# 128-deep local scores and values, and front masks of two 64-wide triangles, in a one-core attention and feed-forward kernel

**Trace summary.** One profiled execution on the slowest core, in us unless ns is written; L12 is line 12 of the kernel. 1 busy time (PEld: TensorE's weight loads), 2 busy tenths in 40 slices (PEclk: granted clock), 3 DMA queues, 4 the chain that ended last, 5 costly groups with the idle time before them and its releaser, 6 DMA issues.

```text
span 437.8 us, 12067 instructions
## 1 busy us (share of the span) xinstructions
PE 356.9 (82%) x5005; PEld 236.8 (54%) x5005; DVE 272.3 (62%) x714; ACT 225.0 (51%) x583; POOL 149.6 (34%) x214
## 2 busy tenths in 40 slices
PE   3237799689798898989999999799999878878564
PEld 2124455456664675566566666566755645645333
DVE  2717207549678347867958956856866677654741
ACT  2310343264475348547647873578498476472421
POOL 4130124140451225136413540362460473332313
PEclk9755659599899958989999999779899999899665
DMA  6360062065000615001500150000000000000000
GB/s 180 95 126 0 4 146 72 19 141 86 4 3 3 146 40 108 1 7 36 106 10 18 46 97 4 3 1 3 18 1 1 15 3 1 15 12 3 13 13 12
DMA packets 33114, 17.67 MB, mean 40 GB/s; under 512 B 1874, under 2 KB 32914, under 8 KB 33060
## 3 DMA queue, kind: packets, MB, share of 16 engines
q1 hardware_dynamic: 32772, 16.78, 17.1%
q10 hardware_dynamic: 288, 0.13, 0.1%
HBM read 9.37 MB, written 7.34 MB: 38 GB/s over the span
## 4 chain that ended last, share of the span: by engine, by line
PE 53%; DVE 17%; ACT 12%; issue 7%; POOL 5%; DMA 3%; SPq 2%; DVEq 0%; POOLq 0%; ACTq 0%
PE fb L879 5%; DVE bmax L1371 4%; PE ffb L1011 4%; PE lb L960 4%; PE fb L797 3%; PE ffb L989 3%; PE ffb L993 3%; PE fb L836 3%; PE lb L946 3%; PE fb L867 3%; DMA Kf<-scr_f 3%; PE ffb L1005 2%; PE fb L838 2%; PE fb L869 2%; PE lb L780 2%
## 5 line engine op out<-in xcount | busy, mean ns | idle before, releaser
L1371 DVE TENSOR_REDUCE bmax<-fb 128x3 f32<-128x384 f32 x128 | 66.7, 548 | 27.9 <-PE fb L839 27.3
L1100 ACT ACTIVATE prob<-fb 128x384 f32<-128x384 f32 x128 | 59.5, 492 | 28.9 <-PE fb L870 28.3
L1270 POOL TENSOR_TENSOR fa__w<-fa__w,fa__c 128x704 f32<-128x704 f32 (+1 forms) x10 | 13.7, 1374 | 81.3 <-DVE fa__w L1500 81.3
L836 PE MATMUL fb<-Kf,Qf 48*128 48x256 bf16 x128 | 32.8, 301 | 10.4 <-DVE bmax L1371 4.9
L838 PE MATMUL fb<-maskb 64*128 64x256 bf16 x128 | 32.9, 301 | 0.0
L867 PE MATMUL fb<-Qf,Kf 51*128 51x256 bf16 x128 | 30.6, 298 | 1.2 <-ACT prob L1100 1.0
L879 PE MATMUL fb<-prob,Vf 128*32 128x128 f32 (+1 forms) x512 | 30.0, 356 | 1.1 <-ACT prob L1100 1.0
L869 PE MATMUL fb<-maskb 64*128 64x256 bf16 x128 | 30.3, 294 | 0.0
L960 PE MATMUL lb<-Vl,probT 32*32 32x9 f32 x2048 | 21.7, 175 | 7.0 <-issue 4.6
L836 PEld LDWEIGHTS fb<-Kf,Qf 48*128 48x128 bf16 x128 | 10.8, 95 | 27.9 <-DVE bmax L1371 16.5
L837 PE MATMUL fb<-Kf,Qf 48*128 48x128 bf16 x128 | 25.9, 235 | 0.0
(11 more groups left out here) (202 smaller groups left out, 939.4 us busy)
## 6 DMA issues: line engine op xcount, KB each, us to landing
scr_f<-partsf SPq DMA_DIRECT2D x16, 192.0 KB, 2.4
Qf<-scr_f SPq DMA_DIRECT2D x16, 192.0 KB, 3.8
Kf<-scr_f SPq DMA_DIRECT2D x16, 192.0 KB, 5.0
scr_f<-partsf SPq DMA_DIRECT2D x16, 128.0 KB, 1.9
...
```

The source lines that it names most:

```text
L836: pe.matmul(S[:, 128:384], Qf[k, g, 128:256], Kf[k, g, 0:256], start=True, stop=True, skip_group_check=True)
L1100: act.activation(prob[:, slot % 8, :], S[:, 0:384], ACT.Exp).then_inc(f.s_exp, 1)
L1270: pool.tensor_tensor(w.w[:, cols], w.w[:, cols], w.c[:, cols], ALU.subtract).then_inc(w.s_hdif, t1 - t0)
L1371: dve.tensor_reduce(bmax[:, h, 1:4], fb[:, h % 2, 0:384].rearrange("p (n k) -> p n k", k=P), AX.X, ALU.max).then_inc(bmax_done, 1)
```

**Starting point.**

| | value |
|---|---|
| time, median of three runs | 444.45 us |
| the profiled execution's own time | 439.61 us |
| its span | 437.8 us |
| mean granted TensorE clock | 0.858 |
| TensorE busy | 356.9 us (82%) |
| VectorE busy | 272.3 us (62%) |
| ScalarE busy | 225.0 us (51%) |
| GpSimd busy | 149.6 us (34%) |
| TensorE busy, 165 to 220 us | 50.38 of 55 us |
| TensorE busy, 220 to 275 us | 53.21 of 55 us |
| TensorE busy, 385 to 438 us | 32.98 of 53 us |
| memset of one Vf tile on GpSimd (128 x 1024 f32) | 0.95 us |

**Task.**

```python
x = x + attn_a(layernorm(x), Wq, Wk, Wv, Wo)      # rope, causal over 256 tokens, softmax, Wo
x = x + ffn(layernorm(x), w_gate, w_up, w_down)   # fp4_linear: operands quantized in blocks of 16
x = x + attn_b(layernorm(x), w_qkv, ln_w, w_proj)
x = x + ffn(layernorm(x), w_gate, w_up, w_down)

# attn_b, the local attention
qkv = einsum('bglc,cd->bgld', x.reshape(B, ng, 32, C), w_qkv)
q, k, v = split(qkv, 3)
q, k = rmsnorm(q, ln_w), rmsnorm(k, ln_w)          # each over 128, then 16 heads of 8
att = einsum('bghqd,bghkd->bghqk', q, k) / sqrt(8)
att = where(tril(32, 32), att, -max); att = softmax(att)
y = einsum('bghqk,bghkd->bghqd', att, v)
return einsum('btc,cd->btd', y.reshape(B, T, C), w_proj)
```

**Patch.** In the front, each of the two mask products of a head covers two blocks of 64 columns (before, one covered two of 128 and one two of 64); the quarter of a diagonal block that is masked throughout comes from two more rows in the stacks Qf and Kf, loaded once as constants. In the local attention the layer norm's scale is applied to the input already; the query is scaled before its transpose; value projection, scores and values are laid out so that the contraction runs over all 128 rows: Kd, Qd and Vd hold zeros outside their head or quarter, scores take 8 products of a batch instead of 32, values 32 instead of 128, the value projection 32 narrow ones instead of 2. Maximum, its subtraction and the exponential of the two token tiles are steps of their own. The order table TIMES is new throughout and its entries are left out here.

```diff
@@ -39,7 +39,9 @@
 NSTACK = HD * NC
-KROWS = NSTACK + 3
+MROWS = NSTACK + 2
+KROWS = MROWS + 3
 VW = 32
...
@@ -456,14 +458,17 @@
 upper = np.where(half[None, :] < half[:, None], NEG, 0.0)
-full = np.full((64, 64), NEG)
-halves = np.concatenate([eye[0:64], eye[64:128], lower, full, full, upper], 1)
+halves = np.concatenate([eye[0:64], eye[64:128], lower, upper], 1)
+tok = np.arange(SEQ)
+q_rows = [tok // 64 == 0, tok // 64 == 2]
+k_rows = [np.where(tok // 64 == 1, NEG, 0.0), np.where(tok // 64 == 3, NEG, 0.0)] + 3 * [np.ones(SEQ)]
 local = np.where(np.arange(LS)[None, :] > (r % LS)[:, None], NEG, 0.0)
...
     "rope": np.stack([cos, cos, sin, sin], 1).astype(np.float32),
-    "ident": np.concatenate([eye, (r[:, None] % LS // HD == np.arange(4)[None, :])], 1).astype(np.float32),
+    "ident": np.concatenate([eye, r[:, None] % LS // HD == np.arange(4)[None, :], r[:, None] // LS == np.arange(4)[None, :]], 1).astype(np.float32),
     "masks": bf16_bits(np.concatenate([eye, np.tile(halves, (2, 1)), np.tile(local, (1, 8))], 1)),
-    "ones": bf16_bits(np.ones((3, PAIRS * SEQ))),
+    "ones": bf16_bits(np.tile(np.stack(q_rows + k_rows), (1, PAIRS))),
 }
...
@@ -492,17 +497,18 @@
-identhm = sb("identhm", [P, P + 4])
-identf, hm = identhm[:, 0:P], identhm[:, P:P + 4]
+identhm = sb("identhm", [P, P + 8])
+identf, hm, quarter = identhm[:, 0:P], identhm[:, P:P + 4], identhm[:, P + 4:P + 8]
 half = sb("half", [P, 4])
...
 ropet = sb("ropet", [P, 4, SEQ])
-maskb = sb("maskb", [P, 5 * P + 8 * LS], BF16)
+maskb = sb("maskb", [P, 4 * P + 8 * LS], BF16)
 identb = maskb[:, 0:P]
 eye_lo, eye_hi = maskb[:, P:2 * P], maskb[:, 2 * P:3 * P]
-m_qk, m_kq = maskb[:, 3 * P:4 * P], maskb[:, 4 * P:5 * P]
-mask_loc = maskb[:, 5 * P:5 * P + 8 * LS]
+m_qk, m_kq = maskb[:, 3 * P:3 * P + 64], maskb[:, 3 * P + 64:4 * P]
+mask_loc = maskb[:, 4 * P:4 * P + 8 * LS]
 wst = sb("wst", [P, 4, D])
...
@@ -547,17 +553,18 @@
 rsl = sb("rsl", [P, 2, T])
+shl = sb("shl", [P, T])
 rql = sb("rql", [P, 2, 4])
-evl = sb("evl", [P, T])
 xnl = sb("xnl", [P, T, D])
...
 qkn = sb("qkn", [P, 2, T, D])
-qTl = sb("qTl", [P, SEQ])
-Kd = sb("Kd", [P, 4, SEQ])
-Vl = sb("Vl", [P, T, H, VL])
-nmaxl = sb("nmaxl", [P, 32])
+Kd = sb("Kd", [P, T * NWIN, GROUPS, LS])
+Qd = sb("Qd", [P, T * NWIN, 4, LS])
+Vd = sb("Vd", [P, T * NWIN, GROUPS, 4, VL])
+nmaxl = sb("nmaxl", [P, T, NWIN * GROUPS])
 probl = sb("probl", [P, T, 4, P])
...
@@ -700,7 +707,8 @@
     for r in range(2):
-        sp.dma_start(Kfs[i][64 * r + NSTACK:64 * r + KROWS, :, :].rearrange("p g t -> p (g t)"), ones.bitcast(BF16)).then_inc(k_loaded, 16)
+        sp.dma_start(Kfs[i][64 * r + NSTACK:64 * r + KROWS, :, :].rearrange("p g t -> p (g t)"), ones.bitcast(BF16)[2:7, :]).then_inc(k_loaded, 16)
+        sp.dma_start(Qfs[i][64 * r + NSTACK:64 * r + MROWS, :, :].rearrange("p g t -> p (g t)"), ones.bitcast(BF16)[0:2, :]).then_inc(k_loaded, 16)
 sp.dma_start(res(1), batch(x, 1)).then_inc(x_loaded[1], 16)
...
@@ -737,7 +745,7 @@
 for r in range(2):
-    row = 64 * r + NSTACK
+    row = 64 * r + MROWS
     sp.dma_start(Qfs[b % RING][row:row + 3, :, :], nmTf[r * 3 * PAIRS:(r + 1) * 3 * PAIRS, :]).then_inc(f_nm_loaded, 16)
...
@@ -826,17 +834,17 @@
     if b == 0:
-        pe.wait_ge(k_loaded, 16 * (1 + 2 * RING))
+        pe.wait_ge(k_loaded, 16 * (1 + 4 * RING))
 if h >= 2:
...
 S = fb[:, r, :]
-k = slice(64 * r, 64 * r + NSTACK)
+k = slice(64 * r, 64 * r + MROWS)
 half_ = slice(64 * r, 64 * r + 64)
...
 pe.matmul(S[:, 0:128], Qf[k, g, 0:128], Kf[k, g, 0:128], start=False, stop=True, skip_group_check=True)
-pe.matmul(ends(S, 0, 128), eye_lo[half_, :], twice(m_qk[half_, :]), start=False, stop=True, skip_group_check=True)
-mm = pe.matmul(ends(S, 64, 64), eye_hi[half_, :], twice(m_qk[half_, 0:64]), start=False, stop=True, skip_group_check=True)
+pe.matmul(ends(S, 0, 64), eye_lo[half_, :], twice(m_qk[half_, :]), start=False, stop=True, skip_group_check=True)
+mm = pe.matmul(ends(S, 64, 64), eye_hi[half_, :], twice(m_qk[half_, :]), start=False, stop=True, skip_group_check=True)
 mm.then_inc(f.s_sc_ps, 1)
...
@@ -866,8 +874,8 @@
 pe.matmul(S[:, 0:128], Kf[k, g, 128:256], Qf[k, g, 128:256], start=False, stop=True, skip_group_check=True)
-pe.matmul(two(S[:, 0:256], 0, 128), eye_hi[half_, :], twice(m_kq[half_, :]), start=False, stop=True, skip_group_check=True)
-mm = pe.matmul(two(S[:, 0:256], 0, 64), eye_lo[half_, :], twice(m_kq[half_, 64:128]), start=False, stop=True, skip_group_check=True)
+pe.matmul(two(S[:, 0:256], 64, 64), eye_hi[half_, :], twice(m_kq[half_, :]), start=False, stop=True, skip_group_check=True)
+mm = pe.matmul(two(S[:, 0:256], 0, 64), eye_lo[half_, :], twice(m_kq[half_, :]), start=False, stop=True, skip_group_check=True)
 mm.then_inc(f_st_ps, 1)
...
@@ -909,8 +917,12 @@
 mm.then_inc(l.s_qkv_ps, 1)
-for t in range(T):
-    mm = pe.matmul(lb[:, 1, SEQ + t * D:SEQ + (t + 1) * D], xnTl[:, t * P:(t + 1) * P], wqkvb[:, 2 * D:3 * D], start=True, stop=True)
+wv = wqkvb[:, 2 * D:3 * D].rearrange("p (g j d) -> p j g d", j=4, d=HD)
+for w in range(T * NWIN):
+    for j in range(4):
+        mm = pe.matmul(lb[j * LS:(j + 1) * LS, 1, SEQ + w * LS:SEQ + (w + 1) * LS], xnTl[:, w * LS:(w + 1) * LS], wv[:, j, :, :],
+                       start=True, stop=True, skip_group_check=True)
 mm.then_inc(l.s_qkv_ps, 1)
...
@@ -921,44 +933,29 @@
 yield
-pe.wait_ge(l_kd, b + 1)
-for i in range(2):
-    pe.matmul(lb[:, i, :], identb, mask_loc.unsqueeze(1).to_broadcast([P, 2, T * P]), start=True, stop=True, skip_group_check=True)
-for gg in range(2):
-    c0 = gg * T * P
-    if gg:
-        mm.then_inc(l_half, 1)
-        yield
-        pe.wait_ge(l_half, b + 1)
-    for t in range(T):
-        for n in range(NWIN):
-            k0 = t * P + n * LS
-            for i in range(2):
-                g = 2 * gg + i
-                rows = slice(32 * g, 32 * g + 32)
-                mm = pe.matmul(lb[n * LS:(n + 1) * LS, i, c0 + t * P:c0 + (t + 1) * P], qTl[rows, k0:k0 + LS],
-                               Kd[rows, :, k0:k0 + LS], start=False, stop=True, skip_group_check=True)
-mm.then_inc(l.s_sc_ps, 1)
-yield
-pe.wait_ge(l.s_nmax, b + 1)
-for i in range(2):
-    mm = pe.matmul(lb[:, i, :], identf, nmaxl[:, 16 * i:16 * i + 16].unsqueeze(2).to_broadcast([P, 16, LS]),
-                   start=False, stop=True, skip_group_check=True)
-mm.then_inc(l_mx_ps, 1)
-yield
+pe.wait_ge(l_qd, b + 1)
...
         yield
-    else:
-        pe.wait_ge(l.s_exp, T * (b + 1))
+    pe.matmul(lb[:, t, :], identb, mask_loc.unsqueeze(1).to_broadcast([P, 2, T * P]), start=True, stop=True, skip_group_check=True)
+    for n in range(NWIN):
+        w = t * NWIN + n
+        mm = pe.matmul(lb[:, t, n * P:(n + 1) * P], Qd[:, w, :, :].rearrange("p j q -> p (j q)"), Kd[:, w, :, :].rearrange("p g k -> p (g k)"),
+                       start=False, stop=True, skip_group_check=True)
+    mm.then_inc(l.s_sc_ps, 1)
+for t in range(T):
+    yield
+    pe.wait_ge(l.s_nmax, T * b + t + 1)
+    pe.matmul(lb[:, t, :], identf, nmaxl[:, t, :].unsqueeze(2).to_broadcast([P, 16, LS]),
+              start=False, stop=True, skip_group_check=True).then_inc(l_mx_ps, 1)
+for t in range(T):
+    yield
     pe.wait_ge(l_probT, T * b + t + 1)
-    for c in range(H):
-        h = 4 * (2 * (c // 4 % 2) + c // 8) + c % 4
+    for g in range(GROUPS):
         for n in range(NWIN):
-            rows = slice(n * LS, (n + 1) * LS)
-            mm = pe.matmul(lb[rows, 0, (t * H + h) * VL:(t * H + h + 1) * VL], probT[rows, t, c // 4, c % 4 * LS:(c % 4 + 1) * LS],
-                           Vl[rows, t, h, :], start=True, stop=True, skip_group_check=True)
+            mm = pe.matmul(lb[n * LS:(n + 1) * LS, t, g * 4 * VL:(g + 1) * 4 * VL], probT[:, t, n, g * LS:(g + 1) * LS],
+                           Vd[:, t * NWIN + n, g, :, :].rearrange("p j e -> p (j e)"), start=True, stop=True, skip_group_check=True)
 mm.then_inc(l.s_o_ps, 1)
...
@@ -1111,7 +1105,10 @@
     act.wait_ge(l.s_xnT_ps, b)
-centre(l, b, xnl, mvl)
+act.wait_ge(l_sh, b + 1)
+for t in range(T):
+    ins = act.activation(xnl[:, t, :], xall[:, b, t, :], ACT.Identity, scale=rsl[:, 1, t:t + 1], bias=shl[:, t:t + 1])
+ins.then_inc(l.s_xn, 1)
 yield
...
@@ -1123,30 +1120,33 @@
 ins.then_inc(l_ss, 1)
-copy(qkn[:, 0, :, :], q4[:, :, 0, :]).then_inc(l_q, 1)
+yield
+act.wait_ge(l_rms, b + 1)
+for t in range(T):
+    ins = act.activation(qkn[:, 0, t, :], q4[:, t, 0, :], ACT.Copy, scale=rql[:, 1, t:t + 1])
+ins.then_inc(l_q, 1)
 yield
 act.wait_ge(l.s_qkv_ps, 2 * b + 2)
-act.wait_ge(l.s_rstd, 2 * b + 2)
-for t in range(T):
-    ins = act.activation(Vl[:, t, :, 0:HD], lb[:, 1, SEQ + t * D:SEQ + (t + 1) * D].rearrange("p (h d) -> p h d", h=H), ACT.Copy,
-                         scale=rsl[:, 1, t:t + 1])
+v = lb[:, 1, SEQ:2 * SEQ].rearrange("p (n d) -> p n d", d=HD)
+for j in range(4):
+    ins = act.activation(Vd[:, :, :, j, 0:HD].rearrange("p w g d -> p (w g) d"), v, ACT.Copy, scale=quarter[:, j:j + 1])
 ins.then_inc(l.s_v, 1)
...
 act.wait_ge(l_qkT_ps, b + 1)
```

(395 more changed lines are left out.)

**Estimate beforehand.** TensorE was taken to bound the middle, one batch's dependent chain the start and end. TensorE loses about 11 us net, two thirds reaching the end, less about 1 us: 444.5 - 6.5 = 438 us, range 429 to 448.

**Outcome.** Run time went down by 4.6%.

The changed kernel takes 422.42 us (median of four runs, 420.24 to 427.52) beside 443.69 us (439.26 to 447.99) for the kernel before: a ratio of 0.954, 95% interval 0.942 to 0.965. In a later comparison it took 423.90 against 442.45 us, a ratio of 0.961 (0.955 to 0.966), 18.6 us. Executions of one kernel differ: all those of the kernel before on record lie between 437.5 and 448.8 us, those of the changed kernel between 420.2 and 427.5 us, and differences of a few us between sessions have to be read with that in mind.

The account below looks back on a forecast made before the run.

Parts of the forecast that it names:

- The local products: Local attention on TensorE: values, value projection and scores in their new form together cost about 2 to 3 us more.
- The narrow products: Local values and value projection: 1,024 records of 32 or 36 columns at an estimated 20 ns, so 20 us.
- The scores: Local attention: scores, 11.1 us before, become 128 records of 156 ns each at most, 17 to 20 us.
- The front masks: Front scores: one mask product per head and pass goes from 256 to 128 moving columns, saving 14 us of TensorE.
- net saving of 11 us: TensorE as a whole: loses about 11 us net, of which about two thirds should reach the end.
- Start and end: Start: VectorE about 1.5 us later; end: +1 to +2 us; 1 us or so not hidden is taken off the gain.
- The eight copies of ScalarE: Local chain: Kd and Qd written in eight copies instead of five, 0.37 us each, +1.1 us in every chain.
- The way to a slower kernel: Narrow 128-deep products cost the full 54 ns, adding 35 us of TensorE against 14 saved: 454 us; chance of slower 0.15.

**Why the prediction was wrong.**

The main cause of the measured gain is the number of TensorE products in the local values, 32 a batch instead of 128; no other part of the change was shown to be worth as much. With that count alone reduced, by leaving out three quarters of the values in the old kernel, at its old order and depth, the time fell from 447.1 to 432.9 us, 14.2 us (ratio 0.969, 0.965 to 0.972). With the count alone put back, the changed kernel took 457.8 us instead of 422.4 us, 35 us more. The size is less sure than the cause: the kernel before lay between 437.5 and 448.8 us over all its executions, and from the lowest of them the reduced count gains 4.6 us. The prediction had 438 us (429 to 448) by another account; the time was 422.4 us.

- **The local products, foreseen as a loss of 2 to 3 us on TensorE: the step that failed, and that put the time below the range.** Their sign was wrong. The narrow products were priced at 20 ns a record, from a row of 128 columns at 54 ns. They took 13 ns (6.8 and 6.4 us for 512 records each), 13.2 us together where 20 was foreseen. The scores came as estimated (19.2 us; 17 to 20 foreseen). The three local groups changed from 37.8 to 32.4 us, 5.4 us less. The loss was also added up high: 20 us and 17 to 20 us against the old 37.8 us make -1 to +2 us, not +2 to +3.
- **The holes were put at nothing.** The row of the old values carried 7.0 us of idle time beside its 21.7 us busy, 4.6 us of it without a releaser; a run of 128 records stood still for 2.00 us in its middle. With the count reduced alone, TensorE's list of waits has no such hole left; with the count put back they were 15.4 us. Busy time and holes together, the group took 28.7 us before and 7.1 us after, 21.6 us less. TensorE's idle time as a whole did not fall (80.9 us before, 84.8 us with the count alone reduced, 85.7 us after), so how much of the holes reaches the end is open.
- **The front masks, foreseen as the whole gain: also failed.** The prediction took 14 us off TensorE and let two thirds of its net saving of 11 us reach the end. The rows did shrink by that much (32.9 to 25.3 us, 30.3 to 24.1 us), but putting the columns back into the changed kernel cost 2.0 us (423.9 to 425.9 us), and twice the columns 4.3 us. Where two heads run side by side in the two halves of the array's rows, the rows of a group count time that another head's products share: about half of the mask products are paired in this way, so some 9 us of the 14 are TensorE's own. Its total busy time rose by 4.9 us when the columns were put back, in another pair of traces not at all. Why only 2.0 us reach the end was not tried. By itself this error would have left the kernel slower than predicted; the local products outweighed it.
- **The holes come at the change of an instruction block.** With all weight-load and matmul records of TensorE counted in order of start, the eighteen holes of over 0.5 us without a releaser (five in the kernel before, four in it with the narrow masks alone, nine in the changed kernel with the count put back) all end 193 or 194 records past a multiple of 256. Each ends 2.2 to 3.0 us after a packet of 16,384 bytes of the instruction queue started. In these three traces such packets follow each other at 3.4 to 3.5 us at the closest; in the eight traces without such holes, at 5.8 us or more. The Trainium skill, "Runtime: NRT & Kernel Launch", section "Instruction fetch mechanics", says that an engine's instructions come in blocks of 16 KiB, 256 instructions, fetched ahead by a queue of their own, and that the cost of a new block is mostly hidden. The traces agree on the blocks: 0.64 MB in 39 packets before, 16.4 KB each, and 0.46 MB in 28 after; 5,005 matmul and 5,005 weight-load records of TensorE, at the 64 bytes each that 256 to a block make, are 0.64 MB. "Mostly hidden" does not fit where 128 records and their weight loads pass in 1.25 us: there are holes of 2.0 us before and up to 2.5 us with the count put back. Which transfer the engine waits for there, and what bounds the rate of the blocks, is not shown. The rows are, of the instruction queue before and after (packets, MB, share), and of the holes before (line, waited for: us, times, longest):

```profile
q8 instruction: 39, 0.64, 0.6%
```

```profile
q8 instruction: 28, 0.46, 0.5%
```

```profile
PE lb L960 <- issue: 4.6, 5, 2.0
PE fb L894 <- issue: 2.1, 1, 2.1
```

- **Depth.** The Trainium skill, "TensorE: Matmul & The Clock Gate", section "Why this matters for your kernels", says that one 32-deep matmul takes the time of a 128-deep one and that distinct row groups run concurrently. The runs agree: 512 records of 36 columns took 7.6 us at depth 32 and 6.8 us at depth 128, and heads in opposite row halves start together.
- **Start and end, foreseen as 1 us lost together.** VectorE did start 1.65 us later (1.5 foreseen), but the first batch left the front only 0.4 us later. The eight copies of ScalarE in the last batch took 3.0 us (373.3 to 376.4) where five took 1.9 us, as foreseen. The last batch's local attention, from its first statistics to its residual, took 31.5 us before (378.55 to 410.0) and 30.5 us after (359.75 to 390.2): not longer, though ScalarE has 16 us more work in the whole kernel.
- **The way to a slower kernel, narrow products at the full 54 ns of the nearest row,** did not come about: 13 ns.
- **What stays open.** The old kernel with the count alone reduced took 432.9 us, still 9 to 10.5 us more than the changed kernel (422.4 and 423.9 us). With the narrow masks as well it took 435.9 us (429.8 to 441.5), 12 to 13.5 us more. The columns of the masks are worth 2.0 us in the changed kernel. So 7 us or more remain for the new order, the steps by halves, the 128-deep scores and the interplay of all of them; they were not separated, and their share may be as large as that of the count. The prediction had no term for the new order. The new order alone does not make the gain: with 128 value products a batch the new kernel is slower than the old one. The new local chain needs it, or one like it: in the old order, adapted by hand, the changed work took 480.0 us.
